# Gated cross-attention block: the attention part's normalised tokens made by ScalarE with scale and bias

**Trace summary.** The page is one execution under the profiler, slowest core; times in us unless marked ns, Lnnn a source line. Parts: engine busy times, 40 slices in busy tenths (PEclk is TensorE's granted clock), DMA queues, the critical chain, the costliest instruction groups (busy, mean ns, idle before and its releaser), DMA issues.

```text
span 1878.1 us, 26505 instructions
## 1 busy us (share of the span) xinstructions
PE 1817.4 (97%) x10824; PEld 1055.3 (56%) x10824; DVE 1269.2 (68%) x1838; ACT 734.2 (39%) x1082; POOL 249.8 (13%) x262
## 2 busy tenths in 40 slices
PE   6888999999999999999999999999999999999999
PEld 5733445444544454444445847748568486584774
DVE  6876666788687877785754775757658667476562
ACT  6443443323333333322222734526336254263450
POOL 0011110112011211211892000000000000000000
PEclk9989999999999999999999999999999999999999
DMA  9349892577347743875117034061340521603401
GB/s 366 96 114 211 196 230 57 118 170 188 94 120 179 177 104 93 217 177 138 57 34 179 1 86 128 23 146 47 84 130 2 128 85 38 177 1 89 126 1 45
DMA packets 308011, 218.42 MB, mean 116 GB/s; under 512 B 254001, under 2 KB 267441, under 8 KB 307890
## 3 DMA queue, kind: packets, MB, share of 16 engines
q1 hardware_dynamic: 276624, 165.72, 34.7%
q10 hardware_dynamic: 31266, 51.02, 10.1%
HBM read 116.54 MB, written 38.80 MB: 83 GB/s over the span
## 4 chain that ended last, share of the span: by engine, by line
PE 70%; DVE 11%; DMA 10%; ACT 4%; issue 3%; SPq 1%; ACTq 1%; POOL 1%; DVEq 0%; POOLq 0%
PE psT L1493 16%; PE psS L1418 9%; PE psD L1418 7%; PE psS L1507 7%; PE psD L1507 7%; PE psS L1493 7%; PE psT L1507 6%; DMA breg<-in_wffn 4%; PE psS L1524 4%; DVE stats L885 2%; PE psT L1401 2%; PE psD L1540 2%; DMA breg<-xn 2%; DMA x_scratch<-xreg 2%; DVE breg L1112 1%
## 5 line engine op out<-in xcount | busy, mean ns | idle before, releaser
L1418 PE MATMUL psS<-areg,breg 128*128 128x512 f16 x1536 | 342.6, 381 | 12.7 <-DMA breg<-xn 12.3
L1418 PE MATMUL psD<-areg,xreg 128*128 128x512 f16 x1488 | 331.4, 380 | 13.5 <-DVE xreg L1005 5.6
L1493 PE MATMUL psT<-wreg 128*128 128x256 f16 x2800 | 311.4, 273 | 0.0
L1493 PEld LDWEIGHTS psT<-wreg 128*128 128x128 fp8e4 x2800 | 274.0, 98 | 33.1
L1418 PEld LDWEIGHTS psS<-areg,breg 128*128 128x128 f16 x1536 | 150.1, 98 | 197.4 <-DMA breg<-xn 16.5
L1418 PEld LDWEIGHTS psD<-areg,xreg 128*128 128x128 f16 x1488 | 144.5, 98 | 189.1 <-issue 13.9
L505 POOL TENSOR_TENSOR rstd<-var,nhalf 128x1 f32<-128x1 f32 x96 | 59.7, 622 | 1396.3 <-DVE var L895 1389.4
L1258 DVE TENSOR_TENSOR areg<-breg,areg 128x512 f16<-128x512 f32 x160 | 108.5, 687 | 39.3 <-ACT areg L809 38.4
L1493 PE MATMUL psS<-wreg 128*128 128x256 f16 x1120 | 128.0, 273 | 0.0
L692 ACT ACTIVATE breg<-breg,cst 128x512 f16<-128x512 f32 x80 | 57.7, 722 | 158.6 <-DMA breg<-in_wffn 121.8
L1493 PEld LDWEIGHTS psS<-wreg 128*128 128x128 fp8e4 x1120 | 109.6, 98 | 12.7
(11 more groups left out here) (209 smaller groups left out, 2593.4 us busy)
## 6 DMA issues: line engine op xcount, KB each, us to landing
breg<-in_wffn ACTq DMA_DIRECT2D x40, 512.0 KB, 4.6
breg<-in_wffn ACTq DMA_DIRECT2D x80, 256.0 KB, 3.5
xreg<-in_x SPq DMA_DIRECT2D x32, 512.0 KB, 4.1
x_scratch<-xreg SPq DMA_DIRECT2D x32, 512.0 KB, 2.6
xreg<-x_scratch SPq DMA_DIRECT2D x32, 512.0 KB, 5.9
out<-xreg SPq DMA_DIRECT2D x32, 512.0 KB, 3.0
xn<-x_scratch SPq DMA_DIRECT2D x14, 512.0 KB, 3.8
breg<-x_scratch SPq DMA_DIRECT2D x14, 512.0 KB, 4.6
```

What stands on the lines that cost most here:

```text
L1418: last = nc.tensor.matmul(half(ps, h), left[:, cols], half(right[:, c, :], h), start=first, stop=final)
L1493: last = nc.tensor.matmul(bank[ps][:, c * HTOK:(c + 1) * HTOK], fc_chunks[i][:, d, k * P:(k + 1) * P], x2T[i][:, part * HD2 + d, :], start ...
```

**Timings so far.**

| what | value |
|---|---|
| median of 3 runs | 1877.69 us (1875.5 to 1880.65) |
| profiled execution: time, span | 1879.94 us, 1878.1 us |
| TensorE busy | 1817.4 us (97%) |
| VectorE busy | 1269.2 us (68%) |
| ScalarE busy | 734.2 us (39%) |
| GpSimd busy | 249.8 us (13%) |
| TensorE busy in 290 to 470 us | 172.52 of 180 us |
| granted clock of TensorE in 0 to 110, 110 to 250, 290 to 470 us | 0.94, 0.94, 1.00 |

**Task.**

```python
def _layernorm(x, axis=-1, eps=1e-05):
    m = jnp.mean(x, axis=axis, keepdims=True)
    v = jnp.var(x, axis=axis, keepdims=True)
    return (x - m) / jnp.sqrt(v + eps)
...
    # cross-attention: q from the normalised tokens, k and v from the context
    q = proj(hs, Wq, bq, S); k = proj(at, Wk, bk, T); v = proj(at, Wv, bv, T)
    scores = jnp.einsum('bhsd,bhtd->bhst', q, k) / scale      # clipped, masked, clipped
    probs = jax.nn.softmax(scores, axis=-1)
    ctx = jnp.einsum('bhst,bhtd->bhsd', probs, v)
    delta = rs * (ctx @ Wo.T + bo)
    delta = (delta - mu) / jnp.sqrt(var + EPS_LN) * ln_gamma + ln_beta
...
    x = x + jnp.tanh(g_xattn[0]) * xattn(_layernorm(x, axis=-1), ctx_2048, ...)
    x = x + jnp.tanh(g_ffn[0]) * ffn(_layernorm(x, axis=-1), w_fc, w_proj)
```

**Modification.** ScalarE makes `xn` as `scale * x + bias`, right before it makes the high half; the bias is `XS - mean * rstd` and takes GpSimd two operations in place of one. VectorE no longer makes `xn`; before it takes the moments of a tile it waits until the tile before is normalised.

```diff
@@ gpsimd, x_norm(i)
                 rsqrt(var1, ln1[0], i, rstd1, ln1[1])
                 pool.wait_ge(ln1[1], i + 1)
-                nc.gpsimd.tensor_scalar(shift1[:, :], mv1[:, 0:1], rstd1[:, 0:1], XS, ALU.mult, ALU.subtract
+                nc.gpsimd.tensor_scalar(shift1[:, :], mv1[:, 0:1], rstd1[:, 0:1], -1.0, ALU.mult, ALU.mult
                                         ).then_inc(shift_ready, 1)
+                pool.wait_ge(shift_ready, 2 * i + 1)
+                nc.gpsimd.tensor_scalar(shift1[:, :], shift1[:, :], XS, None, ALU.add).then_inc(shift_ready, 1)
@@ scalar
             def x_hi_part(i):
+                act.wait_ge(shift_ready, 2 * (i + 1))
+                if i:
+                    act.wait_ge(x_turned, 32 * i)
+                nc.scalar.activation(xn[:, :], x_slot(i), ACT.Identity, scale=rstd1[:, 0:1], bias=shift1[:, 0:1]
+                                     ).then_inc(xn_ready, 1)
                 act.wait_ge(xn_ready, i + 1)
                 act.wait_ge(x_turned, 32 * i)
                 nc.scalar.activation(x_hi, xn[:, :], ACT.Copy).then_inc(x_hi_done, 1)
@@ vector
             def ln1_part(i):
+                if i:
+                    dve.wait_ge(xn_ready, i)
                 ln1_moments(i)
                 moments_done(ln1, i)
                 ln1_aggregate(i)
-
-            def xn_part(i, first=False):
-                dve.wait_ge(ln1[1], i + 1)
-                dve.wait_ge(shift_ready, i + 1)
-                if not first:
-                    dve.wait_ge(x_turned, 32 * i)
-                nc.vector.tensor_scalar(xn[:, :], x_slot(i), rstd1[:, 0:1], shift1[:, 0:1],
-                                        ALU.mult, ALU.subtract).then_inc(xn_ready, 1)
@@ vector, start-up
             ln1_part(0)
-            xn_part(0, first=True)
             weight_lo(0, PAIRS - 1, wq_f32, wq_hi, wq_lo)
...
             for c in range(2, DC):
                 prep_lo(0, c, a_hi, a_lo, psA[0], a_hi_done, a_lo_done)
-            xn_part(1)
@@ vector, prep_step(s, nb)
                 residual(s - 1)
                 a_lo_parts(range(0, 3))
-                xn_part(s + 2)
                 a_lo_parts(range(3, 5))
                 x_lo_part(s + 2)
```

**Effect.** Change in run time: -0.78%.

| | before | after |
|---|---|---|
| median | 1875.19 us (17 runs, 1865.21 to 1882.2) | 1859.8 us (17 runs, 1853.43 to 1868.37) |
| ratio to before, 95% interval | | 0.9922 [0.9902, 0.9941] |
| profiled execution: time, span | 1879.94, 1878.1 us | 1865.62, 1863.8 us |
| VectorE busy | 1269.2 us | 1242.1 us |
| ScalarE busy | 734.2 us | 773.9 us |

The kernel became 15.4 us faster by the medians, 0.78% by the ratio. The interval excludes both "no change" and the 2 us that were forecast. Both profiled executions are 5 to 6 us longer than the median of their kernel.

The account below looks back on a forecast made before the run. TensorE was taken to bound the kernel where the change acts. Start-up 1.8 us net plus 0 to 1 us in steady steps made about 2 us, hence 1875.7 us, range 1871.0 to 1880.5.

Parts of the forecast that it names:

- The start-up gives 1.8 us net: Start-up, where VectorE is the chain: 3.0 us gained before the first clipping, less 1.2 us for ScalarE's new operation.
- 3.0 us at the first clipping: Start-up: the first clipping of scores comes some 3 us earlier, 1.0 us from the first normalisation and 2.0 from the second.
- 1.2 us at the third tile: Chain to the first residual: ScalarE's high half at 139.16 us stands behind weight sums, so the new operation costs 1.24 us.
- The second normalisation: Start-up: 0.81 us and 1.68 us of waiting go, but what follows needs GpSimd's maximum; counted as 2.0 us gained.
- The first gave nothing: First normalisation, start-up: 0.81 us and a 1.24 us wait go, but ScalarE's key copies are awaited; counted as 1.0 us.
- ScalarE's new operation takes 1.24 us: Each of 32 normalisations on ScalarE costs 1240 ns, read from a like Identity operation; about 40 us more ScalarE work.
- In the steady steps TensorE gains 0 to 1 us: Steady steps: ScalarE makes tokens in idle time, halves come 1 to 2 us sooner, yet TensorE gains 0 to 1 us in all.
- The argument that the turning waits behind the load and the residual's store: Steady steps: turning queues behind the load at 209.24 us, which waits for the residual's store, so TensorE gains about nothing.
- 12.3 us of waits for turned halves, and 4.5 us for the first clipping: Between start-up and feed-forward part: TensorE waits in only a few places, 12.3 us for turned low halves, 4.5 us once.
- The way to the other side: ScalarE's order delays the new operation; 8 turned-half waits grow 1.24 us each, net +8 us, 1886 us; slower had 0.08.

**Why the prediction was wrong.**

The forecast was 1875.7 us, 2 us faster, with 0.80 on "within 0.3%". It came out 15.4 us faster by the medians (ratio 0.9922, interval 0.9902 to 0.9941).

**The main cause.** In the steps that also make the feed-forward weights ternary, TensorE did not set the pace alone. Beside it ran a ring: VectorE's operations in order, a hop to ScalarE for the high half of the tokens, and a load of raw weights that goes out only when VectorE has freed its slot. Ten of its turns took 19.0 to 24.8 us, 21.0 us on average, against 20.72 us of matmuls per step; the turn read in full took 21.61 us. So VectorE fell behind, and in some steps TensorE waited. The change took 1.08 us of VectorE work and most of a wait for ScalarE out of the ring, and then the matmuls led: VectorE waited for scores 17 times in 330 to 860 us, 4 times before.

Three results show it. With 1.08 us of unrelated VectorE work at the old place the gain was gone (ratio 1.0001, interval 0.9976 to 1.0025), although ScalarE still made the tokens early and their low halves were still turned in 4.0 us (3.9 us after the change, 6.6 us before). With the later loads of raw weights left out, the old kernel ran at 0.992, and there the change gave only 3.0 us; this takes the loads' traffic away as well as their place in the ring. With the change made only for the tiles normalised in the ternary steps the ratio was 0.9941 (0.992 to 0.9962), about 11 us.

**Step by step.**

- *The start-up gives 1.8 us net (3.0 us at the first clipping, less 1.2 us at the third tile).* It agrees within what could be measured. The change for the first two tiles alone, to be compared with the 3.0 us, gave 0.9973 (0.9951 to 0.9995), 5 us with 1 to 9 us possible; between the two kernels without raw loads it was 3.0 us by the medians. In the profiled pair the first clipping came 1.9 us earlier, not 3. The second normalisation gave 2.5 us: VectorE's last operation before it began 0.6 us later than before the change. The first gave nothing by then: VectorE waited 1.17 us for GpSimd's first maximum. Behind the third tile TensorE was 1.5 us ahead (162.69 us before, 161.14 us after), but about 10 us at half clock before the change and about 3 us after it lie in between, so the 1.2 us cannot be read by themselves.
- *ScalarE's new operation takes 1.24 us.* Held: 1229 ns. The Trainium skill's page "ScalarE: Activation LUTs", section "Rules for kernel authors", budgets about 0.3 us per operation with the bias read per partition and 0.83 ns per element, which gives an estimate of 1.15 us for 1024 elements. The trace has 7% more, with the scale read per partition too.
- *In the steady steps TensorE gains 0 to 1 us.* **This step failed**: the change for the tiles normalised in the ternary steps alone gave about 11 us. The term was argued from one step at 205 us, in the first batch, and carried to all 32 tiles. In that batch most of the 10.36 us blocks of matmuls follow one another. From about 355 us on most steps have five chunks of ternary work, and there VectorE waited more for ScalarE, its signs and the loads behind them than for TensorE. The argument that the turning waits behind the load and the residual's store was right, but the residual itself was late, being in VectorE's queue, and less work in the ring brought it forward.
- *12.3 us of waits for turned halves, and 4.5 us for the first clipping, are all that TensorE waits for.* The list left out 5.6 us of waiting for VectorE's residual (L1005), of which 4.4 us ended at 681.72 us. Its 12.3 us were used only as what could grow, but 7.0 us of them lay in 330 to 860 us and came from the late ring. In that stretch TensorE's waits fell from 17.8 to 6.5 us. From the clipping of tile 8 to that of tile 31 the profiled pair gained 15.2 us: these 11.3 us, and about 3.4 us because 6.8 us at half clock were gone.
- *The way to the other side* (each of 8 waits for turned halves grows by 1.24 us, +8 us) did not happen: 8 waits became 3, and ScalarE made the tokens in time in which it had waited for them. But one wait grew in the profiled execution, in the first batch, from 1.74 us (ended at 264.82 us) to 4.15 us (263.66 us), with 6.8 us at half clock behind it. The turning that it waited for had been issued 4.8 us earlier than before the change and landed only 1.2 us earlier; why is open.

**What stays open.** Giving VectorE back about 1.0 us per tile in the old kernel at another place, by moments taken over fewer columns, gave 0.3% only (0.997, 0.9952 to 0.9987), while the unrelated operation in the changed kernel took back everything and not a part. So a microsecond of VectorE's time has no fixed worth in this ring; the hop to ScalarE and the landing of the loads have a share that was not run by itself. Leaving the loads out does not say how much was their landing time in the ring and how much their traffic. On the loads the traces give a hint: from the issue of the load behind the third chunk of a step to the sign that needs it, it took 6.3 us on average before (3.5 to 8.4) and 5.1 us after (4.7 to 6.1). Before, at 390.43 us, that load went out together with the turning of the tokens' low half (390.35 us); after, it went out at 423.76 us, ahead of the turning at 425.72 us. The Trainium skill's page "DMA: Bandwidth & Descriptors", section "Issuing engines are not separate DMA queues", says that transfers started by different engines run on the same 16 DMA engines and interleave. The trace agrees as far as it goes: that load, issued by ScalarE, landed after 7.7 us, and the turning, issued by SyncE, after 8.0 us (398.40 us). That this overlap made the load slower was not tested, and one step earlier after the change a load that went out with the turning (405.05 and 405.00 us) took 4.7 us, no longer than the 4.8 us of the one that went ahead.

**What to carry to other kernels.**

A TensorE share of 97% does not say that TensorE alone sets the pace. Look, stage by stage, at whether the helper engine that consumes its results ever waits for it. Where VectorE finds the scores ready in nearly every step, VectorE is at its limit too, and a microsecond out of its round can be worth something: here 0.2 us per tile with the shorter moments, and 0.5 us per tile by what the unrelated operation took back. Read at least one step of each kind before carrying a reading to all; a step with extra background work has another critical ring. Small waits of the leading engine that recur in one stage are what a late helper looks like from there.

**What was not expected of the hardware.**

TensorE's waits can cost more than themselves. The longest wait of the kernel before in 330 to 860 us:

```profile
681.72 2.72 PE L1418 MATMUL psD<-areg,xreg 128*128 128x512 f16 x6 [4.40 <-DVE xreg L1005]
```

The granted clock around it; columns: stretch, us, then busy time of TensorE, weight load, VectorE, ScalarE and GpSimd with counts, granted clock, DMA share, GB/s:

```profile
676.00:680.50 4.50, 1.32 (x24) 1.14 (x21) 4.32 (x10) 2.87 (x4) 2.21 (x4) 1.00 0.91 165
681.00:687.50 6.50, 5.78 (x32) 3.73 (x33) 4.69 (x5) 1.52 (x2) 1.01 (x1) 0.50 0.47 161
688.00:700.00 12.00, 12.00 (x129) 8.39 (x127) 7.03 (x6) 4.15 (x5) 0.00 (x0) 1.00 0.00 1
```

The clock stood at 1.00 (2.4 GHz), fell to 0.50 (1.2 GHz) about 0.9 us before the wait ended, and was back at 1.00 some 7 us later. Matmuls in such a stretch take twice their time, as this group of 6 shows: 2.72 us, against 1.47 us for 6 at full clock. So 6.8 us at half clock cost up to 3.4 us on top of the wait. In the eight traces each of the 13 half-clock stretches between 140 and 860 us, 3.4 or 6.8 us long, begins within 1.6 us of the end of a TensorE wait of 2.2 to 4.6 us. Not every such wait has one behind it: 4 of 17 had none, all of 2.2 to 2.4 us. The two kernels without raw loads had no half-clock stretch there. So a ring that makes TensorE wait can cost more than the waits themselves.
